# First twelve tiles of the dense stage in another order, the first two z tiles by ScalarE and GpSimd

**Trace summary.** The page is one execution under the profiler, slowest core; times in us unless marked ns, Lnnn a source line. Parts: engine busy times, 40 slices in busy tenths (PEclk is TensorE's granted clock), DMA queues, the critical chain, the costliest instruction groups (busy, mean ns, idle before and its releaser), DMA issues.

```text
span 899.5 us, 21060 instructions
## 1 busy us (share of the span) xinstructions
PE 891.9 (99%) x8102; PEld 792.5 (88%) x8102; DVE 807.8 (90%) x1060; ACT 173.7 (19%) x334; POOL 477.5 (53%) x607
## 2 busy tenths in 40 slices
PE   8999999999999999999999999999999999999998
PEld 6899988888888888888888888888888888888887
DVE  7999999888898898898889888889898888889997
ACT  6999810011111111100011111111100011111110
POOL 3799964455545444555454554454454545554431
PEclk9999999999999999999999999999999999999999
DMA  8964789999999999999999999999999999999941
GB/s 231 243 170 127 161 176 213 219 221 213 206 190 196 198 194 195 191 191 182 198 193 202 195 190 192 178 196 198 194 193 189 190 194 197 198 191 193 187 85 36
DMA packets 93848, 168.78 MB, mean 188 GB/s; under 512 B 10496, under 2 KB 12288, under 8 KB 93824
## 3 DMA queue, kind: packets, MB, share of 16 engines
q0 software_dynamic: 69632, 134.23, 82.2%
q1 hardware_dynamic: 23312, 33.58, 13.1%
q10 hardware_dynamic: 880, 0.66, 0.2%
HBM read 285.87 MB, written 16.78 MB: 336 GB/s over the span
## 4 chain that ended last, share of the span: by engine, by line
PE 84%; DVE 12%; DMA 2%; issue 1%; ACT 1%; POOL 0%; SPq 0%; POOLq 0%
PE acc_a L950 47%; PE acc_b L950 24%; PE acc_c L950 12%; DVE forms L621 3%; DVE ring L608 2%; DVE stage L615 2%; DVE acc_c L587 2%; DMA stage<-in_adj_dram 1%; PE acc_b L1022 1%; DVE ring L667 1%; DVE ring L671 1%; PE p_max L950 0%; DVE ring L679 0%; DMA out_dram<-stage 0%; ACT ring L384 0%
## 5 line engine op out<-in xcount | busy, mean ns | idle before, releaser
L950 PE MATMUL acc_a<-forms,ring 128*128 128x256 f16 x4064 | 484.7, 272 | 0.3 <-DVE ring L683 0.3
L950 PEld LDWEIGHTS acc_a<-forms,ring 128*128 128x128 f16 x4064 | 396.3, 98 | 48.6 <-DVE ring L683 0.6
L308 POOL DMA_DIRECT2D stage<-in_adj_dram x256 | 148.9, 584 | 232.9 <-DVE ring L671 210.6
L950 PE MATMUL acc_b<-forms,ring 128*128 128x257 f16 (+1 forms) x2048 | 266.2, 273 | 0.1
L950 PEld LDWEIGHTS acc_b<-forms,ring 128*128 128x128 f16 x2048 | 199.9, 98 | 24.8 <-DVE ring L679 0.6
L671 DVE STREAM_TRANSPOSE ring<-stage 128x1024 uint32<-128x1024 uint32 x128 | 155.9, 1218 | 36.5 <-PE acc_c L950 36.2
L464 ACT ACTIVATE work<-acc_a 128x512 f32<-128x512 f32 x64 | 38.1, 596 | 665.3 <-PE acc_a L950 665.3
L683 DVE TENSOR_TENSOR ring<-ring 128x2048 f16<-128x2048 f16 x128 | 158.8, 1241 | 4.3
L667 DVE STREAM_TRANSPOSE ring<-stage 128x1024 uint32<-128x1024 uint32 x128 | 158.4, 1237 | 1.5 <-DMA stage<-in_adj_dram 1.5
L950 PE MATMUL acc_c<-forms,ring 128*128 128x257 f16 x1024 | 133.7, 273 | 0.0
L323 POOL TENSOR_TENSOR work<-work,biasb 128x512 f32<-128x512 f32 x32 | 42.7, 1333 | 138.3 <-DMA work<-out_dram 138.3
(11 more groups left out here) (84 smaller groups left out, 543.9 us busy)
## 6 DMA issues: line engine op xcount, KB each, us to landing
stage<-in_adj_dram POOLq DMA_DIRECT2D x256, 512.0 KB, 9.0
out_dram<-stage SPq DMA_DIRECT2D x64, 128.0 KB, 2.3
work<-out_dram SPq DMA_DIRECT2D x128, 64.0 KB, 3.1
out_dram<-work SPq DMA_DIRECT2D x124, 64.0 KB, 1.7
stage<-in_x_dram SPq DMA_DIRECT2D x60, 128.0 KB, 3.2
stage<-in_x_dram ACTq DMA_DIRECT2D x4, 64.0 KB, 3.0
stage<-in_x_dram SPq DMA_DIRECT2D x4, 64.0 KB, 2.9
ring<-in_L_gnn_weight_dram SPq DMA_DIRECT2D x2, 128.0 KB, 3.3
```

Of the source, the lines that this page charges most:

```text
L308: pool.dma_start(stage[K * q:K * q + K, slot], adj_v[p, y, q]).then_inc(staged[slot], 16)
L950: last = nc.tensor.matmul(acc[to], ring_e[:, b, left, w, :, e], forms[:, 2 * (8 * y + w0 + w) + e, right, 0:width], start=(fresh and c == ...
```

**Timings so far.**

| | before |
|---|---|
| time, median of 3 | 900.44 us |
| the profiled execution | 901.22 us, span 899.5 us |
| TensorE busy | 891.9 us (99%) |
| VectorE busy | 807.8 us (90%) |
| GpSimd busy | 477.5 us (53%) |
| ScalarE busy | 173.7 us (19%) |

**Computes.**

```python
h = jnp.maximum(_layernorm(x), 0.0)                    # x: 8192 x 256 fp32, adj: 8192 x 8192 int32 of 0 and 1
a = adj.astype(x.dtype)
x1 = a @ h / jnp.sum(a, axis=1, keepdims=True)
out = x + jnp.concatenate([x1, h], axis=1) @ weight + bias     # weight: 512 x 256
```

**Patch.**

- z of tiles 0 and 1: ScalarE copies it, scaled, from PSUM to `z_copy` (`copy_z`), in SBUF space behind the weights; GpSimd adds it to x (`add_z`) in its steps 6 and 7. The store of the first x block waits for both additions (`z_added`), and `z_done` counts two tiles fewer.
- TensorE, tile 0 and 1: part 1 of the z product of tile 0 comes after the g product of tile 1; the products of a half run with c outside and u inside, and the first waits only for the first half (c = 0) of the high weight, which ScalarE now writes in two pieces.
- The constant products read a tile of `forms` that GpSimd sets first, and wait for it alone; there are 29 instead of 24 ahead of the first transpose.
- ScalarE's and VectorE's order of the first tiles is changed as shown.

```diff
     LATE = (23, 29)
-    WARM, FILL = 24, 12
+    WARM, FILL = 29, 12
     STATS, RELU, TRANS, EVAC, TOP, REST = 7, 3, 1, -1, -2, -3
...
         spread = w_ring[:, 4 * F + P:4 * F + 2 * P]
+        z_copy = w_ring[:, 6 * F:10 * F].rearrange("p (j u f) -> p j u f", j=2, u=2)
         h_ring = ring[:, 1].rearrange("p s c -> p (s c)").bitcast(fp32)
...
-        ident16 = ident.bitcast(fp16)
...
         consts = sem("consts")
+        tile_ready = sem("tile_ready")
         cstep = sem("cstep")
...
         z_done = sem("z_done")
+        z_copied = sem("z_copied")
+        z_added = sem("z_added")
         unscale_ready = sem("unscale_ready")
...
             def store_z(b):
-                sp.wait_ge(z_done, 2 * b + 2)
+                if b == 0:
+                    sp.wait_ge(z_added, 2)
+                else:
+                    sp.wait_ge(z_done, 2 * b)
                 for g in (0, 2, 1, 3):
...
+            pool.memset(forms[:, 0, 0, 0:2 * P], 1.0).then_inc(tile_ready, 1)
             step(pool.memset(ident[:, :], 0.0))
...
+            def add_z(j):
...
+                pool.wait_ge(z_copied, j + 1)
+                z = xb[j // 2 % XR][:, :, j % 2]
+                pool.tensor_tensor(z, z_copy[:, j], z, ALU.add).then_inc(z_added, 1)
...
                 right_sums(s + EVAC)
+                if s in (6, 7):
+                    add_z(s - 6)
                 if s == LOAD_AT:
...
-            def high_weight(i):
+            def high_weight(i, c):
                 act.wait_ge(wscale_ready, 1)
-                nc.scalar.activation(w_half[:, 0, :, i], wsb[:, :, i], ACT.Copy, scale=wscale[:, 0:1]).then_inc(w_high, 1)
+                nc.scalar.activation(w_half[:, 0, c, i], wsb[:, c, i], ACT.Copy, scale=wscale[:, 0:1]).then_inc(w_high, 1)
...
+            def copy_z(j):
...
+                act.wait_ge(gz_done, j + 1)
+                act.wait_ge(unscale_ready, 1)
+                nc.scalar.activation(z_copy[:, j], p_gz[j % 2][:, 1].rearrange("p (u f) -> p u f", u=2), ACT.Copy,
+                                     scale=unscale[:, 0:1]).then_inc(z_copied, 1)
...
             sqrt_var(1)
-            high_weight(0)
-            high_weight(1)
+            high_weight(0, slice(0, 1))
+            high_weight(0, slice(1, 2))
+            high_weight(1, slice(0, FC))
             relu(1)
...
             sqrt_var(3)
+            high_hT(2)
             take_g(1)
-            high_hT(2)
+            relu(3)
+            copy_z(0)
             high_forms(0)
-            relu(3)
+            high_hT(3)
             sqrt_var(4)
             take_g(2)
-            high_hT(3)
+            copy_z(1)
             relu(4)
...
-                dve.wait_ge(w_high, i + 1)
+                dve.wait_ge(w_high, i + 2)
                 nc.vector.scalar_tensor_tensor(out=w_half[:, 1, :, i], in0=wsb[:, :, i], scalar=wscale[:, 0:1],
...
             first_square(1)
+            back_scales()
+            first_half_root(1)
+            norm_last(1)
             first_half(2, 0)
-            first_half_root(1)
-            back_scales()
-            norm_last(1)
             first_half(2, 1)
+            first_join(2)
             split_weight(0)
-            first_join(2)
+            norm_root(2)
+            first_half(3, 0)
+            first_square(2)
+            first_half(3, 1)
+            first_half_root(2)
+            low_hT(1)
+            norm_last(2)
             split_weight(1)
-            first_half(3, 0)
-            norm_root(2)
-            first_half(3, 1)
-            first_square(2)
-            low_hT(1)
-            first_half_root(2)
             first_join(3)
-            norm_last(2)
             norm_stats(4)
+            norm_root(3)
             norm_stats(5)
-            norm_root(3)
-            norm_stats(6)
             first_square(3)
             first_half_root(3)
+            norm_last(3)
             low_hT(2)
-            norm_last(3)
+            norm_stats(6)
+            dve.wait_ge(unscale_ready, 1)
+            dve.wait_ge(vstep, marks["back"])
             norm_stats(7)
...
             join_parts(4)
-            dve.wait_ge(unscale_ready, 1)
-            dve.wait_ge(vstep, marks["back"])
-            make_z(0)
+            low_hT(3)
             norm_root(4)
...
             norm_last(4)
-            low_hT(3)
-            make_z(1)
             norm_stats(8)
...
             norm_stats(9)
+            low_forms(1)
             low_hT(4)
             make_z(2)
+            low_hT(5)
             norm_stats(10)
-            low_hT(5)
-            low_forms(1)
             make_z(3)
...
                             pe.wait_ge(hT_ready, j + 1)
-                        for u in range(2):
-                            for c in range(FC):
+                        for c in range(FC):
+                            if j == 0 and i == 0 and a == 0:
+                                pe.wait_ge(w_high, c + 1)
+                            for u in range(2):
                                 nc.tensor.matmul(out[:, u], hT[:, j % 2, a, u, c, :], wparts[:, 0, c, cols],
...
-                after(pe, z_done, j - 1)
+                if j in (2, 3):
+                    pe.wait_ge(z_copied, j - 1)
+                after(pe, z_done, j - 3)
                 weigh(j, 1, 0)
...
                     pe.wait_ge(g_out, NQ)
-                    pe.wait_ge(z_done, NQ)
+                    pe.wait_ge(z_done, NQ - 2)
                 pe.wait_ge(s1_ready, n + 1)
...
                 for i in range(n):
-                    nc.tensor.matmul(acc_b[:, 0, 0:2 * P], ident16[:, 0:P], ident16, start=True, stop=True)
...
+                    nc.tensor.matmul(acc_b[:, 0, 0:2 * P], forms[:, 0, 0, 0:P], forms[:, 0, 0, 0:2 * P],
+                                     start=True, stop=True)
...
+            pe.wait_ge(tile_ready, 1)
+            constant_products(WARM)
             pe.wait_ge(consts, 1)
-            constant_products(WARM)
             transpose_h(0)
...
             constant_products(FILL)
-            pe.wait_ge(w_high, 1)
             pe.wait_ge(hT_high, 1)
             weigh(0, 0, 0)
-            pe.wait_ge(w_high, 2)
+            pe.wait_ge(w_high, 3)
             weigh(0, 1, 0)
...
             weigh(0, 0, 1)
+            weigh_g(1)
             pe.wait_ge(w_ready_z, 1)
             weigh(0, 1, 1)
-            for j in range(1, 4):
+            transpose_h(2)
+            weigh_z(1)
+            for j in range(2, 4):
                 weigh_g(j)
...
             pe.wait_ge(g_out, NQ - 1)
-            pe.wait_ge(z_done, NQ - 1)
+            pe.wait_ge(z_done, NQ - 3)
             for c in range(CHUNKS):
```

**Forecast.** TensorE, without a gap from 35 to 60 us, was taken to carry delays to the end: x 6.6 us late, less 2 us of earlier start and half a microsecond of slack, gives 900.4 + 4.1 = 904.5 us, range 900.5 to 907.5.

**Effect.** The edit cost 0.83% of the run time.

| | before | after |
|---|---|---|
| time, median | 900.68 us (6 runs, 900.21 to 901.53) | 908.34 us (6 runs, 907.33 to 908.82) |
| the profiled execution | 901.22 us, span 899.5 us | 908.82 us, span 907.1 us |
| mean granted clock | 1.0 | 0.996 |

The ratio is 1.0083, 95% interval 1.0072 to 1.0094: the kernel is 7.7 us slower. The forecast was 904.5 us with a range from 900.5 to 907.5.

What follows compares the result with a forecast made beforehand.

Steps and rivals of the forecast that it cites:

- TensorE keeps what it gains, and a hold-up of another engine after 35 us is lost: TensorE has no gap from 35 to 60 us, so it keeps a start gain; later hold-ups of other engines are lost.
- The late store lets x block 8 arrive at 50.7 us, 6.6 us too late: Sync queue: first store waits for GpSimd's additions until about 42.6 us, so x block 8 reaches VectorE 6.6 us late.
- some 8 us: From the additions' end to x block 8's arrival: four stores 1.75 us, landing 2.3, four more stores, loads 3.2.
- Half a microsecond of slack comes off: Between VectorE, 4.6 us later than before, and TensorE: half a microsecond of slack leaves about 4 us on TensorE.
- From tile 4 on all runs 2 us earlier, which comes off the loss: Start: 1.4 us of TensorE idle and some half microsecond gained; the 2 us shift turns 6.6 us late into 4.6.
- strongest way to not slower: GpSimd's additions run much earlier, in idle time before 35 us; block lands in time, 2 us stay: 898.5 us.
- GpSimd's lag of 2.7 us falls into the wait and isn't added: GpSimd, behind its two additions: its lag of 2.7 us falls into the same wait for x block 8, adding nothing.

**Why the prediction missed the size.**

The main cause of the 7.7 us is the late store of the first x block. It waits for two additions on GpSimd that end at 42.4 us; behind it, in one queue, come four more stores and then the loads of x block 8, which need the stored buffer and land just before 51 us. VectorE has to take its statistics of tile 16 from them; it does so at 50.98 us instead of 44.11, and TensorE stands still for 4.9 us. The kernel before, with nothing changed but that this one store waits until about 42 us, took 907.78 us, beside 908.34 for the whole change and 900.6 for before. Of these 7.7 us 1.3 come from TensorE's clock, which fell during that stall.

Point by point:

- **TensorE keeps what it gains, and a hold-up of another engine after 35 us is lost.** The second half is right: the lateness after the wait (8.0 us at the transpose of tile 13) is 7.7 us at the end. The first half had nothing to show, as there was no gain to keep.
- **The late store lets x block 8 arrive at 50.7 us, 6.6 us too late.** Right, and near in size: the statistics stood at 50.98 us, 6.9 us later than before. GpSimd was done at 42.4 us (forecast 42.6). The forecast put "some 8 us" from there to the arrival, a sum that its terms don't fix: 1.75 us of stores, 2.3 of landing and 3.2 for the loads are 7.25, and 9.0 with the next four stores behind the landing. The trace has 8.5 us: the eight stores are issued from 42.43 us on, the loads from 47.16 on, and VectorE starts at 50.98.
- **Half a microsecond of slack comes off.** Right in kind: VectorE was 6.9 us late, and TensorE's first products behind the wait 6.1 us (53.15 us against 47.04), so the slack was 0.8 us.
- **From tile 4 on all runs 2 us earlier, which comes off the loss.** This is the step that failed. TensorE's idle time from 10 to 25 us was 1.44 us before and 1.54 after: the gaps moved and didn't close. ScalarE's copy frees the accumulator sooner, so that the z products of tile 2 start at 19.45 us instead of 20.46, but then TensorE waits 0.93 us for relu of tile 4, which started at 22.10 us after and at 21.29 before. Most of these 0.8 us is the arrival of the weights, which varies between executions: VectorE took their maximum at 6.73 us in this one and at 6.12 before, and at 5.93 to 6.78 in three more executions with the new order. Counted from that maximum, the transpose of tile 7, which comes ahead of the first addition, stood 24.93 us later before and 24.80 after (24.59 in another execution of the old order). So the start was neither faster nor slower in itself, to some 0.3 us. Taking two passes of z off VectorE brought nothing because the next relu was no earlier for it: that reason is read from the traces and was not tested by itself. With the additions moved to where GpSimd does them by 31 us the whole change took 900.92 us, against 900.71 before. The forecast's strongest way to not slower, 898.5 us with much earlier additions, was right that the block then lands in time, and wrong in the 2 us that it kept.
- **Not in the forecast, that is, put at nothing: the clock after the wait.** During the stall the granted clock fell, and the first 24 products after it took 4.45 us at a mean grant of 0.56, that is, mostly at 1.2 GHz instead of 2.4; before, 48 products take 5.00 us, so 24 take 2.5. That is 1.9 us on TensorE. Of it 1.3 us counts in the end, as VectorE is 6.5 us late behind the same load and would be the next limit: with 43 unused products set into the wait the clock stayed at 1.00 and the kernel took 907.01 us instead of 908.34. The Trainium skill, TensorE: Matmul & The Clock Gate, section "HAM oscillation — how this bites in real kernels", tells of this pattern: a wait for a DMA lets the gate fall to half rate, and the work after it starts slow. The trace agrees: the grant is 1.00 when TensorE falls idle at 48.2 us and 0.50 from 51 to 57 us.
- **GpSimd's lag of 2.7 us falls into the wait and isn't added.** Right in kind. With the additions in place and the store freed the kernel took 902.59 us, 1.9 us over before; yet the change with both costs stands only 0.6 us above the kernel with the late store alone. The Trainium skill, GPSIMD Engine Reference, section "Performance versus the Vector engine", gives about 2.6 cycles per element at 1.2 GHz for two inputs, by which an estimate for 512 elements is 1.1 us. The trace had 1.28 us for one addition, and the measurement decides.

Both misses were needed to leave the range. Without the 2 us the forecast's own sum is 900.4 + 6.1 = 906.5 us, still inside it; with the clock's 1.3 us it is 907.8, near the 908.34 measured. Seen from the traces: VectorE's z of tile 10, its second after the wait, is 6.5 us late (54.82 us, before 48.30), the kernel whose clock was kept up is 6.3 us slower than before, and the clock adds 1.3 us.

**What to carry to other kernels.**

When a write to a buffer is moved to another engine or later, follow the buffer: who stores it, what stands behind that store in its queue, who needs the buffer next, and when that data was due in the old trace. Here two passes of 0.75 us saved on VectorE were paid for with a load that came 6.9 us late. An expected gain from filled gaps should be counted only where the engine that ends the last gap becomes earlier too, and a new stall of TensorE of some microseconds is to be priced with the slow products that follow it.

**What was not expected of the hardware.**

The granted clock fell within a stall of 4.9 us, and it came back in the middle of full work: 24 products after it took 4.45 us, and the next stretch, from 58 to 63 us, has 48 in 5.00. With the late store put into the kernel before, the stall was 6.0 us, and the first eight products after it took 1.87 us, where eight took 1.10 in the run that kept TensorE busy. There the clock fell later in the stall and came back sooner (TensorE's busy time and products come second, the granted clock third from the end):

```profile
48.00:52.00 4.00, 0.00 (x0) 0.00 (x0) 1.19 (x3) 0.00 (x0) 0.00 (x0) 1.00 0.92 263
52.00:57.00 5.00, 4.02 (x25) 3.15 (x26) 5.00 (x11) 4.76 (x9) 3.86 (x6) 0.66 0.87 241
```

The grant was 1.00 for the first 5 us without work and again from 56 us on; in the changed kernel it was 0.50 from 51 to 57 us. So the longer of the two stalls had the fewer slow products, and the 1.3 us is the price of one stall, not a rule.

A GpSimd addition of 128x512 fp32 took 1.28 us with two different input tiles and 1.04 us with one tile given twice.
